# Channel sums in two fp32r passes, later normalisation, and a reordered head and end in a residual conv kernel

### What is the reference?

```python
B, C, HW = 16, 768, 32 * 32        # x: (16, 768, 32, 32), fp32

def _gn(v, G=32, eps=1e-5):        # group norm without gain
    ...
def _L0_conv_ref(x, W1, b1, g1, beta1, W2, b2, g2, beta2, W3, b3):
    h = jnp.transpose(x, (0, 2, 3, 1))
    h = jnp.einsum('bhwc,oc->bhwo', h, W1) + b1
    h = jax.nn.gelu(_layernorm(h, g1, beta1), approximate=False)   # over the 768 channels
    h = jnp.einsum('bhwc,oc->bhwo', h, W2) + b2
    h = jax.nn.gelu(_layernorm(h, g2, beta2), approximate=False)
    h = jnp.einsum('bhwc,oc->bhwo', h, W3) + b3
    return jnp.transpose(h, (0, 3, 1, 2))

def _L1_conv_ref(x, W, b):         # squeeze and excite
    x_se = x.mean(axis=(2, 3))
    x_se = jnp.einsum('bc,oc->bo', x_se, W) + b
    return x * hardsigmoid(x_se)[:, :, None, None]

x = x + _L0_conv_ref(_gn(x), W1, b1, g1, beta1, W2, b2, g2, beta2, W3, b3)
x = x + _L1_conv_ref(_gn(x), W, b)
```

### What does the change do?

The sum over the channels no longer is one fp32 product of `ones` with `sqsum`: ScalarE copies `sqsum` to an fp32r tile `ss_hi`, VectorE subtracts it from `sqsum` into `ss_lo`, and TensorE does two fp32r passes into one bank. They stand at the begin of steps 3 and 4 instead of the last third of step 2 and the middle of step 3. What follows them (the variance, its way over DRAM, `normalise`, GELU) moves by about a step, with blocks 0 and 1 normalised in step 5 and 2 and 3 in step 6. In the head VectorE takes the statistics of x ahead of the centring of W1, and two weight sums S1 and S2 move behind the first operands. At the end ScalarE copies the spread means from PSUM into `xs` in the order of LW's columns, VectorE works on four output rows and ScalarE on two, and each of the two issues one DMA for a row on a queue of its own. The declarations of the new tiles and semaphores are left out.

```diff
@@ -125,7 +125,7 @@
     if n > 0 and fast(n - 1):
-        found += [(2, 2, ("ln0", n - 1)), (3, 1, ("ln1", n - 1))]
+        found += [(3, 0, ("ln0", n - 1)), (4, 0, ("ln1", n - 1))]
     if r == 5:
@@ -143,7 +143,7 @@
 W2_PIECES = ["W11", "W12", "W22", "S1", "S3", "S2", "S4"]
-W2_TURN = {(0, 7, 1): (0, 1), (1, 1, 0): (2, 3), (1, 3, 2): (4, 5), (1, 4, 1): (6, 7), (1, 5, 1): (8, 9),
+W2_TURN = {(0, 7, 1): (0, 1), (1, 1, 2): (2, 3), (1, 3, 2): (4, 5), (1, 4, 1): (6, 7), (1, 5, 1): (8, 9),
            (1, 6, 2): (10, 11)}
@@ -151,6 +151,7 @@
 STAGES = 4
+END_DVE = 4
 N_W2 = 3 * FAST
@@ -487,13 +494,13 @@
                     if n > 0 and fast(n - 1):
-                        if k == 2:
+                        if k == 3:
                             turn_var(n - 1, 0)
-                        if k == 3:
+                        if k == 4:
                             store_rstd(n - 1, 0)
...
                             spread_rstd(n - 1, 0)
-                        if k == 4:
+                        if k == 5:
                             store_rstd(n - 1, 1)
@@ -519,9 +526,9 @@
                         load_residual(2 * q)
-                    if (r, k) == (4, 4):
+                    if (r, k) == (4, 5):
                         load_residual(2 * q + 1)
-                    if (r, k) == (4, 5) and nxt:
+                    if (r, k) == (4, 6) and nxt:
                         load_x(2 * q + 2)
@@ -544,16 +551,12 @@
 
-            for o in range(T):
-                if o < HALF:
-                    sp.wait_ge(out_ready, T * (B - 1) + o + 1)
-                else:
-                    sp.wait_ge(out2_ready, o - HALF + 1)
-                for tile in range(TILES):
-                    sp.dma_start(out_v[B - 1, :, o:o + 1, tile * TOK:(tile + 1) * TOK],
-                                 grp[:, place(PAIRS - 1, "Yb"), tile, o:o + 1, :]).then_inc(end_stored, 16)
+            for o in range(END_DVE):
+                sp.wait_ge(out_ready, T * (B - 1) + o + 1)
+                sp.dma_start(out_v[B - 1, :, o, :].rearrange("p (a n) -> p a n", a=TILES),
+                             grp[:, place(PAIRS - 1, "Yb"), :, o, :]).then_inc(end_stored, 16)
             wait_stored(sp, B - 1)
-            sp.wait_ge(end_stored, 16 * T * TILES)
+            sp.wait_ge(end_stored, 16 * T)
 
@@ -567,8 +570,10 @@
                 claim("small", ln_read, 2 * fasts(n) + tile + 1)
-                pe.wait_ge(sq_used, 4 * fasts(n) + tile + 3)
-                nc.tensor.matmul(small[0:1, :], ones[:, 0:1], sqsum[:, tile, :], start=True, stop=True).then_inc(ln_made, 1)
+                pe.wait_ge(ss_high, 2 * fasts(n) + tile + 1)
+                nc.tensor.matmul(small[0:1, :], ones_r[:], ss_hi[:], start=True, stop=False)
+                pe.wait_ge(ss_low, 2 * fasts(n) + tile + 1)
+                nc.tensor.matmul(small[0:1, :], ones_r[:], ss_lo[:], start=False, stop=True).then_inc(ln_made, 1)
 
@@ -669,12 +674,12 @@
                 mm.then_inc(wt_ready, 1)
+            gx_sum(0, 0)
+            gx_sum(0, 1)
             for m in range(2):
...
                 nc.tensor.matmul(small[:, 0:1], ones[:], wmean[:, 8 + m:9 + m], start=True, stop=True).then_inc(b_made, 1)
-            gx_sum(0, 0)
-            gx_sum(0, 1)
             for n in range(JOBS):
@@ -725,6 +730,12 @@
                 nc.scalar.activation(a_hi[:, m % OPS], operand(n, j), ACT.Copy).then_inc(hi_ready, 1)
+
+            def ln_high(n, tile):
+
+                act.wait_ge(sq_used, 4 * fasts(n) + tile + 3)
+                wait(act, ln_made, 2 * fasts(n) + tile)
+                nc.scalar.activation(ss_hi[:], sqsum[:, tile, :], ACT.Copy).then_inc(ss_high, 1)
 
@@ -831,33 +842,34 @@
                             square(n - 1, 3)
+                            ln_high(n - 1, 0)
                         if n == 0:
...
                         high(n, 3)
-                        if late:
-                            ln_var(n - 1, 0)
                         if r == 2 and q > 0:
...
                         if late:
-                            ln_var(n - 1, 1)
+                            ln_var(n - 1, 0)
+                            ln_high(n - 1, 1)
                         high(n, 4)
...
                         high(n, 5)
+                        if late:
+                            ln_var(n - 1, 1)
                         copy_out(n, 1)
-                        if late:
-                            gelu(n - 1, 0)
                         if r == 0 and q > 0:
...
                         if late:
+                            gelu(n - 1, 0)
                             gelu(n - 1, 1)
@@ -895,12 +907,17 @@
                             square(n - 1, 3)
-                    if r == 4 and k in (2, 3):
-                        ln_var(n - 1, k - 2)
+                            ln_high(n - 1, 0)
+                    if r == 4 and k == 3:
+                        ln_var(n - 1, 0)
+                        ln_high(n - 1, 1)
                     if k == 3:
                         high(n, 3)
-                    if r == 4 and k in (4, 5):
-                        gelu(n - 1, k - 4)
+                    if r == 4 and k == 4:
+                        ln_var(n - 1, 1)
+                    if r == 4 and k == 5:
+                        gelu(n - 1, 0)
+                        gelu(n - 1, 1)
                     if r == 5 and nxt:
@@ -923,25 +940,30 @@
                 act.dma_start(vec[:, n, :], v.rearrange("(p t) -> p t", p=P)).then_inc(vec_loaded, 16)
-            for tc in range(HALF + 1):
+            for tc in range(T):
                 take_row(tc)
             high_w1(0)
-            for tc in range(HALF + 1, T):
-                take_row(tc)
-            high_w1(1)
             prep(0, 0)
             high(0, 0)
+            high_w1(1)
             high(0, 1)
...
                     job_plain(n)
+            act.wait_ge(mean_made, 1)
+            act.wait_ge(xstat_ready, 12 * B)
+            nc.scalar.activation(xs[:, 0:C].rearrange("p (j t) -> p t j", t=T),
+                                 products[:].rearrange("p a b -> p (a b)")[:, 0:C].rearrange("p (t j) -> p t j", t=T),
+                                 ACT.Copy).then_inc(mean_copied, 1)
             act.wait_ge(gate_ready, B)
-            for o in range(HALF, T):
+            for o in range(END_DVE, T):
                 t = grp[:, place(PAIRS - 1, "Yb"), :, o, :]
...
                     .then_inc(out2_ready, 1)
+                act.wait_ge(out2_ready, o - END_DVE + 1)
+                act.dma_start(out_v[B - 1, :, o, :].rearrange("p (a n) -> p a n", a=TILES), t).then_inc(end_stored, 16)
 
@@ -1037,8 +1059,6 @@
                 dve.wait_ge(sq_ready, 4 * fasts(n) + no + 1)
-                if first:
-                    wait(dve, ln_made, 2 * fasts(n) + tile - 1)
                 part = sq[:, no % 2]
@@ -1051,6 +1071,13 @@
                 dve.nop(nofuse=True).then_inc(sq_step, 1)
+
+            def ln_low(n, tile):
+
+                dve.wait_ge(ss_high, 2 * fasts(n) + tile + 1)
+                wait(dve, ln_made, 2 * fasts(n) + tile)
+                nc.vector.tensor_tensor(ss_lo[:], sqsum[:, tile, :], ss_hi[:].bitcast(F32), ALU.subtract) \
+                    .then_inc(ss_low, 1)
 
@@ -1251,6 +1278,7 @@
                 low(n, 2)
+                t_sum(n, 3)
                 s_sum1(2, "S3", "W11", "W21", ALU.subtract)
@@ -1298,6 +1326,8 @@
                     if k == 2:
+                        if late:
+                            ln_low(n - 1, 0)
                         t_sum(n, 3)
@@ -1311,26 +1341,27 @@
                         add(n, 0)
+                        if late:
+                            ln_low(n - 1, 1)
                         if r == 0:
...
                     if k == 4:
-                        if late:
-                            normalise(n - 1, 0)
                         low(n, 5)
...
                         if late:
+                            normalise(n - 1, 0)
                             normalise(n - 1, 1)
-                            normalise(n - 1, 2)
                     if k == 6:
                         add(n, 1)
+                        low(n + 1, 0)
                         if late:
+                            normalise(n - 1, 2)
                             normalise(n - 1, 3)
-                        low(n + 1, 0)
                         if r == 0:
@@ -1368,7 +1400,9 @@
                     if k == 3:
-                        if r == 5:
+                        if r == 4:
+                            ln_low(n - 1, 1)
+                        else:
                             gn_var(1, im)
@@ -1382,9 +1416,10 @@
                         y_stats(n, k - 4)
-                        if r == 4:
-                            normalise(n - 1, k - 4)
-                        else:
+                        if r == 4 and k == 5:
+                            normalise(n - 1, 0)
+                            normalise(n - 1, 1)
+                        if r == 5:
```

(47 more changed lines are left out.)

### What did one profiled run look like?

How to read it: one execution, slowest core, us unless ns; L and a number is a source line. 1 busy time by engine, 2 the same in 40 slices (tenths; PEclk the granted TensorE clock), 3 DMA queues, 4 the chain that set the end, 5 groups by cost and what they waited for, 6 DMA issues and landing times.

```text
span 2400.2 us, 26315 instructions
## 1 busy us (share of the span) xinstructions
PE 2292.6 (96%) x9876; PEld 1823.3 (76%) x9876; DVE 1856.8 (77%) x2208; ACT 1371.5 (57%) x1480; POOL 107.1 (4%) x108
## 2 busy tenths in 40 slices
PE   5879999999999999999999999999999999999995
PEld 4668787777877777777887778777787777877784
DVE  7888678787787878786878768787678787787755
ACT  4667535764367724776356753577535774377721
POOL 0000000000000000000000000000000000000000
PEclk8989999999999999999999999999999999999998
DMA  6687757657577657765587465956757766577642
GB/s 233 217 296 247 261 182 294 232 205 278 173 264 252 245 196 260 249 247 200 195 302 257 176 217 196 343 195 217 266 186 286 242 224 250 205 268 262 221 147 105
DMA packets 175086, 557.55 MB, mean 232 GB/s; under 512 B 32496, under 2 KB 40944, under 8 KB 141680
## 3 DMA queue, kind: packets, MB, share of 16 engines
q1 hardware_dynamic: 149808, 508.65, 59.1%
q10 hardware_dynamic: 25152, 47.21, 5.5%
HBM read 483.94 MB, written 71.74 MB: 232 GB/s over the span
## 4 chain that ended last, share of the span: by engine, by line
PE 47%; issue 32%; DVE 9%; DMA 6%; ACT 3%; POOL 2%; SPq 0%; ACTq 0%; POOLq 0%; DVEq 0%
PE products L657 16%; PE products L659 15%; PE products L660 15%; DMA xs<-in_x 3%; DMA bc<-r_dram 2%; DVE grp L1058 2%; POOL scal L966 1%; PE small L571 1%; DMA r_dram<-scal 1%; DVE grp L1072 1%; DVE a_lo L998 1%; DVE ystat L1081 1%; DVE grp L1024 1%; ACT grp L704 1%; ACT a_hi L727 1%
## 5 line engine op out<-in xcount | busy, mean ns | idle before, releaser
L657 PE MATMUL products<-a_hi,wr 128*128 128x512 f32 x3168 | 1254.8, 396 | 40.2 <-DVE grp L1033 20.2
L659 PE MATMUL products<-a_hi,wr 128*128 128x512 f32 x3168 | 1238.4, 391 | 0.0
L660 PE MATMUL products<-a_lo,wr 128*128 128x512 f32 x3168 | 1237.0, 390 | 0.0
L657 PEld LDWEIGHTS products<-a_hi,wr 128*128 128x128 f32 x3168 | 597.9, 189 | 227.5 <-issue 95.8
L998 DVE TENSOR_TENSOR a_lo<-grp,a_hi 128x1536 fp32r<-128x1536 f32 x288 | 505.3, 1754 | 317.3 <-ACT a_hi L727 310.0
L727 ACT ACTIVATE a_hi<-grp 128x1536 fp32r<-128x1536 f32 x288 | 426.8, 1484 | 512.0 <-DVE grp L1024 278.0
L660 PEld LDWEIGHTS products<-a_lo,wr 128*128 128x128 f32 x3168 | 597.4, 189 | 126.4
L659 PEld LDWEIGHTS products<-a_hi,wr 128*128 128x128 f32 x3168 | 597.9, 189 | 118.5
L743 ACT ACTIVATE grp<-grp,vec 128x512 f32<-128x512 f32 x384 | 284.2, 804 | 191.7 <-DVE grp L1058 191.6
L1058 DVE TENSOR_TENSOR grp<-grp,bc 128x1536 f32<-128x1536 f32 x128 | 220.9, 1751 | 70.6 <-DMA bc<-r_dram 70.5
L704 ACT ACTIVATE grp<-products,vec 128x512 f32<-128x512 f32 x384 | 235.0, 679 | 2.3 <-PE products L660 2.0
(11 more groups left out here) (100 smaller groups left out, 564.3 us busy)
## 6 DMA issues: line engine op xcount, KB each, us to landing
wr<-w_dram SPq DMA_DIRECT2D x249, 1152.0 KB, 8.7
grp<-in_x SPq DMA_DIRECT2D x64, 768.0 KB, 12.9
grp<-in_x SPq DMA_DIRECT2D x32, 1536.0 KB, 13.4
out<-grp ACTq DMA_DIRECT2D x60, 768.0 KB, 7.4
xs<-in_x SPq DMA_DIRECT2D x42, 512.0 KB, 8.5
bc<-r_dram SPq DMA_DIRECT2D x64, 256.0 KB, 5.1
xs<-in_L_conv_W SPq DMA_DIRECT2D x35, 384.0 KB, 14.5
sq<-in_L_conv_W SPq DMA_DIRECT2D x32, 384.0 KB, 12.7
```

Of the source, the lines that this page charges most:

```text
L657: nc.tensor.matmul(acc, hi, a_hi[:, a, c, :], start=(fresh and c == 0), stop=False, skip_group_check=True)
L659: nc.tensor.matmul(acc, lo, a_hi[:, a, c, :], start=False, stop=False, skip_group_check=True)
L660: mm = nc.tensor.matmul(acc, hi, a_lo[:, a, c, :], start=False, stop=(c == HALF - 1), skip_group_check=True)
```

### How long did it take before?

| | |
|---|---|
| median of 3 runs | 2399.91 us (2398.71 to 2405.1) |
| the profiled execution, its own time | 2401.93 us |
| span of the profile | 2400.2 us |
| TensorE (PE) busy | 2292.6 us, 96% |
| VectorE (DVE) busy | 1856.8 us, 77% |
| ScalarE (ACT) busy | 1371.5 us, 57% |
| GpSimd (POOL) busy | 107.1 us, 4% |
| granted TensorE clock, mean | 0.985 of full speed |
| DMA, mean over the span | 232 GB/s |

### What did the forecast say?

The prediction took TensorE to bound the stages. From 2399.9 us it took 44 for the sums, added 5 for new waits, and took 3 for the head and 2 for the end: 2356 us, range 2344 to 2378 us.

### What happened to the run time?

Run time went up by 0.8%.

| | before | changed |
|---|---|---|
| median | 2400.4 us (7 runs) | 2421.2 us (7 runs, 2419.23 to 2422.8) |
| ratio to before | | 1.008, 95% interval 1.0066 to 1.0093 |
| span of the profile | 2400.2 us | 2420.2 us |

The account below looks back on a forecast made before the run.

Parts of the forecast that it names:

- Two cheap passes save 0.69 us a sum, 44 us, all of it on the path.: At 64 channel sums on TensorE, two fp32r passes take 0.46 us instead of about 1.15 us, saving 44 us.
- TensorE bounds the stages: Between 140 and 2360 us TensorE works 58.9 of each 60 us, so it sets the pace.
- some 20 us: Sum of TensorE's listed waits between 140 and 2360 us, beside the idle time ahead of the channel sums.
- The copy and the subtraction cost some small waits, 5 us.: In the fast jobs, added work on nearly full VectorE and on ScalarE gives TensorE new waits of 5 us.
- VectorE's idle time of 3.81 us ahead of a normalisation is given back.: Later blocks give back this VectorE idle time, since the spread statistic has landed by then.
- Head, "3 us": Before the products: statistics of x taken first and weight sums moved into job 0 save 3 us.
- end, "2 us": At the end, six row products at 0.88 instead of 1.41 us save 3.2 us, less a 1.1 us copy: 2 us.
- The strongest way to the other side: VectorE and ScalarE hand next operands over 1.5 us late in each of 32 fast jobs: 2410 us; slower, chance 0.02.

Follow-up runs that it names:

- the run without the split work: Kernel before with two fp32r passes near the old places, without ScalarE's copy and VectorE's subtraction, low part left out of the statistic: 2388.61 us, ratio 0.9955.

### Why was the prediction wrong?

The forecast was 2356 us, 44 us faster, and the kernel is about 20 us slower. In what follows the six jobs of a pair of images are told by their place, first to sixth. The first four are the fast ones of seven steps, and the channel sums and the normalisation run in the second to the fifth.

**The main cause.** The cheaper sums do take 44 us of work off TensorE, but it waits all the more: the idle time listed ahead of its instructions, between the first and the last product pass, went from 51 to 107 us. The largest part is 33 us ahead of the first step of the third, fourth and fifth job, where 20 us ahead of the last step of the second and third job went away. There TensorE waits for VectorE's last addition, which frees the bank and which the later normalisation and GELU have pushed back; with the later normalisation and GELU alone such waits were 19.7 us. By parts, each the ratio to before times 2400 us: head and end alone gave 3 us (ratio 0.9987). The later normalisation and GELU alone cost 11 us (1.0045, interval 1.0031 to 1.0058). The whole change with the old fp32 sum costs 15 us (1.0061), so 7 us are left for the later place of the sums and its interplay; that rest is a difference of runs, inside the reach of their intervals, and the later place was not run by itself. The whole change costs 19 us (1.008), so the two fp32r passes with their copies and subtractions brought no gain: they cost some 5 us at their late places, where the intervals overlap, and 4 us at the old ones (1.0015). The clock has no part in this loss: passes at the lower clock cost 12.5 us before and 11.8 us in the changed kernel.

**"Two cheap passes save 0.69 us a sum, 44 us, all of it on the path."** The size was right (1.27 us between the ordinary passes became 0.69 us, and the pass behind is 0.11 us quicker); "all on the path", and with it "TensorE bounds the stages", was the step that failed. With TensorE's work as changed at about the old places, and no copy or subtraction, the kernel took 2388.6 us, 11 us less than before. Each job with sums should have become 1.4 us shorter. The fourth and the fifth gave up 0.8 and 1.3 us, the second 0.3 us (46.8 to 46.5) and the third nothing (47.9 to 47.9). In the third job the second addition, which frees the bank for step 7, comes at the end of a chain that starts with the DMA of the statistic, and its wait before was already 1.97 us at the place shown here:

```profile
1069.49 0.47 PE L657 MATMUL products<-a_hi,wr 128*128 128x512 f32 x1 [1.97 <-DVE grp L1033]
```

In that run this wait grew by 0.8 us a job, and the other 0.7 us went to the clock: behind five of the seven waits of pairs 1 to 7 the passes started 0.43 us apart for a while, where it was behind two of seven before. Over the kernel the passes at the lower clock cost 23.0 us where it was 12.5 us, so about 10 of the 33 us that did not come were lost in this way and not in the waits themselves. In the second job it was waits for ScalarE's copy out of a bank, ahead of step 5, 8.1 us where it was 1.3 us.

A wait of TensorE that recurs in each such job says that something else sets the pace there. Before the change there were 20.2 us in 15 of these waits. The prediction has "some 20 us" as the sum of all waits between 140 and 2360 us; that is this one group, and the groups listed there sum to 43 us. The Trainium skill ("Perfetto Trace Analysis", Identifying the Most-Contended Engine) picks the engine with the highest occupancy as the one to optimise first, and for TensorE warns against the busy share as a measure of headroom. TensorE was the busiest engine here, at 96%, and 44 us less work on it gave 11 us.

The Trainium skill ("FP8 and Floating Point Precision", TensorE Precision Notes) has true fp32 as four passes through the array. The trace agrees: the first pass behind the fp32 sum started 0.95 us after it, and four passes at 0.227 us are 0.91 us.

**"The copy and the subtraction cost some small waits, 5 us."** Mis-sized. With them the two passes took 2402.1 us and without them 2388.6 us: 14 us by the ratios, more than the passes had gained. TensorE's waits for ScalarE's bank copies went from 8.1 to 14.4 us, and 8.7 us of waits for the subtraction came in. VectorE was busy for only 78% of the span in the changed kernel, but what counts is where the work stands: the subtraction waits for ScalarE's copy (44.1 us of VectorE's idle time there), and this for VectorE's sum, and all three are ahead of an operand or a bank.

**"VectorE's idle time of 3.81 us ahead of a normalisation is given back."** The idle time did go, from 70.6 us to 0.0, and it brought nothing. It was a gap in an engine that then still had its addition done by the time the next job began. The later order put four normalisations, six GELUs and the next job's first operand ahead of the last addition; TensorE's waits for additions went from 20.2 to 36.8 us. The order alone made the kernel 9 us slower by the medians (2409.4 against 2400.05 us) and 11 us by the ratio.

**Waits for weights, which the prediction had at nothing.** They went from 6.4 to 16.7 us: a wait ahead of the third job of the whole kernel grew from 5.7 to 8.6 us, and seven waits ahead of step 2 of the fifth job came in, 7.8 us. What delays these weights stays open. The DMA that spreads the second statistic moved one step later in SyncE's queue, and weight loads stand behind it: in one third job they were issued 9.1 instead of 3.7 us into step 5. But no pass waited for those. With the later normalisation alone, and SyncE's queue in the old order, the waits for weights were 15.2 us, and with the old fp32 sum in the changed kernel, with SyncE's queue in the new order, 11.6 us.

**Head, "3 us", and end, "2 us".** The products began 4.4 us earlier, but the third job began within 0.2 us of where it had, behind that longer wait for its weights. The end became 1.3 us shorter and not 2 us. The copy of 1.1 us in the sum stands in no row, and it took 1.51 us, which is 0.4 us of the difference. Both together gave 3 us by themselves by the ratio, 1.6 us by the medians.

**"The strongest way to the other side".** Operands handed over late by the normalisation and GELU in two steps, 2410 us: the direction and the cause are near to what came, and it had got a chance of 0.02. What came late was the addition that frees a bank, by 1.4 to 1.7 us, at the begin of three jobs of a pair. The 2410 us do not follow from its own terms: 1.5 us in each of 32 jobs are 48 us, which gives 2404 us on top of the forecast and more than 2440 us if the saving is used up first. What was missed is that the loss comes on top of a saving that hardly exists.

Moving the last addition between the two last normalisations took away nearly all waits at the begin of jobs (33 us to 0.2 us), and the kernel still became slower, 2429.6 us. Waits for weights grew to 31.3 us and those for the parts of the sum from 16.6 to 34.2 us, so that the waits as a whole stayed (106.8 and 104.2 us), and the passes at the lower clock cost 22.0 us where it was 11.8 us. Which of the chains would have to be shortened first, and whether any order of this work makes a gain of the two passes, stays open.

### What carries over to other kernels?

Before counting a saving on the busiest engine as time, look by job or by stage at whether that engine waits there at all: a wait that recurs in one job of each period says that a saving may be worth little in this job. Here waits of about 0.9 and 1.9 us stood in two of four jobs, and 0.3 us and nothing of 1.4 us came through in them. Look at the granted clock behind the waits too, since a saving can be lost there. Idle time on a helping engine isn't always slack that moving its work later can fill; follow each moved piece to the semaphore that the busiest engine waits on, and also to what stands behind it in a DMA-issuing queue. Split a change with several parts into runs of one part each: here the later normalisation alone (+11 us), head and end alone (-3 us) and the two passes alone (+4 us) explained more than the sum did.

### What did the runs show of the hardware?

- A short wait of TensorE can cost more than itself. With the two passes alone, behind an idle time of 2.83 us the granted clock fell to 0.50 (1.2 GHz), and 13 passes started about 0.43 instead of 0.23 us apart. Without the split work it stayed at 1.00 behind an idle time of 2.68 us at the same place of the program, and fell behind one of 2.41 us in a later pair. In the kernel before it fell behind 2.08 us and not behind 1.97 us. By the time lost, about 10 us in a run went this way: 23.0 us in the run without the split work, where it was 12.5 us before.
- An fp32 product of 128x1 by 128x512 held TensorE for 1.04 us and slowed the pass behind it by 0.11 us, where two fp32r passes of the same shape took 0.23 us each.
- VectorE's product of two 128x768 tiles with a sum started 0.88 us apart with both in SBUF in the order of memory, and 1.41 us apart with one in PSUM and both in strided order.
